# A graph network layer: the 0/1 matrices of the group that TensorE picks are made by ScalarE in two operations instead of by VectorE in one

**Trace summary.** The page is one execution under the profiler, slowest core; times in us unless marked ns, Lnnn a source line. Parts: engine busy times, 40 slices in busy tenths (PEclk is TensorE's granted clock), DMA queues, the critical chain, the costliest instruction groups (busy, mean ns, idle before and its releaser), DMA issues.

```text
span 995.6 us, 18624 instructions
## 1 busy us (share of the span) xinstructions
PE 876.5 (88%) x5002; PEld 580.0 (58%) x5002; DVE 549.6 (55%) x1371; ACT 297.1 (30%) x543; POOL 744.0 (75%) x787
## 2 busy tenths in 40 slices
PE   4665499999999999999999999999999878887786
PEld 3565366666666665565566556666666545555454
DVE  5864355555555565555555555555555544544443
ACT  4873222332223222222222222222322222222222
POOL 7777777777777777777777777777777777777773
PEclk9986599999999999999999999999999999999999
DMA  9558655555555555555555455555555444444431
GB/s 231 166 181 223 183 148 140 136 136 139 139 141 135 137 146 137 135 137 138 135 135 132 136 130 132 139 138 141 136 136 139 130 122 121 122 122 122 119 87 35
DMA packets 116920, 137.75 MB, mean 138 GB/s; under 512 B 51692, under 2 KB 75168, under 8 KB 116627
## 3 DMA queue, kind: packets, MB, share of 16 engines
q1 hardware_dynamic: 78920, 77.47, 28.9%
q0 software_dynamic: 24896, 51.04, 21.1%
q10 hardware_dynamic: 13000, 8.05, 2.8%
HBM read 123.83 MB, written 15.82 MB: 140 GB/s over the span
## 4 chain that ended last, share of the span: by engine, by line
POOL 31%; PE 25%; issue 16%; DMA 14%; ACT 7%; DVE 5%; ACTq 2%; SPq 1%; POOLq 0%; DVEq 0%
POOL G L369 18%; POOL x_sb L369 13%; PE bank L708 9%; DMA out_dram<-res 7%; PE bank L694 5%; PE bank L722 5%; ACT H L600 5%; PE bank L702 4%; DMA p_planes<-p_part 2%; DMA G<-q_table,idx_all 1%; DMA G<-in_x_dram,idx_all 1%; ACTq L246 1%; DVE onehot L876 1%; DVE res L904 1%; DVE t_win L900 1%
## 5 line engine op out<-in xcount | busy, mean ns | idle before, releaser
L369 POOL DMA_INDIRECT G<-q_table,idx_all x452 | 431.8, 955 | 137.8 <-issue 134.5
L893 DVE TENSOR_TENSOR_SCAN S<-rowbuf,S,bank 128x512 f32<-128x512 bf16 x195 | 249.5, 1279 | 381.0 <-PE bank L708 379.3
L369 POOL DMA_INDIRECT x_sb<-q_table,idx_all x284 | 271.0, 954 | 86.6 <-issue 84.1
L600 ACT ACTIVATE H<-bank,b_col 128x512 f32<-128x512 f32 x196 | 134.7, 687 | 643.6 <-PE bank L694 352.6
L722 PEld LDWEIGHTS bank<-ST,L 128*42 128x42 f32 x1568 | 160.9, 118 | 150.3 <-ACT ST L606 147.3
L708 PE MATMUL bank<-H,w_sb 128*128 128x512 f32 x392 | 223.1, 651 | 23.8 <-ACT H L600 0.3
L722 PE MATMUL bank<-ST,L 128*42 128x129 f32 x1568 | 212.4, 277 | 0.7 <-ACT ST L606 0.7
L694 PE MATMUL bank<-ident,G 128*128 128x128 f32 x988 | 141.8, 287 | 25.3 <-DMA G<-q_table,idx_all 25.1
L694 PEld LDWEIGHTS bank<-ident,G 128*128 128x128 f32 x988 | 125.1, 194 | 61.7 <-DMA G<-q_table,idx_all 31.5
L714 PE MATMUL bank<-ident,S 128*128 128x128 f32 x784 | 118.9, 275 | 0.0
L708 PEld LDWEIGHTS bank<-H,w_sb 128*128 128x128 f32 x392 | 59.2, 190 | 99.5 <-ACT H L600 99.5
(11 more groups left out here) (91 smaller groups left out, 350.1 us busy)
## 6 DMA issues: line engine op xcount, KB each, us to landing
rowbuf<-rows_dram SPq DMA_DIRECT2D x196, 256.0 KB
G<-q_table,idx_all POOLq DMA_INDIRECT x452
p_win<-p_planes SPq DMA_DIRECT2D x196, 31.5 KB
x_sb<-q_table,idx_all POOLq DMA_INDIRECT x284
x_win<-in_x_dram SPq DMA_DIRECT2D x196, 21.0 KB
out_dram<-res ACTq DMA_DIRECT2D x194, 21.0 KB
p_planes<-p_part SPq DMA_DIRECT2D x12, 336.0 KB
out_dram<-in_x_dram ACTq DMA_DIRECT2D x1, 3125.0 KB, 14.0
```

Source lines behind the costliest of these rows:

```text
L369: pool.indirect_dma_start(edge_rows(g, t), None, q_table[:, :], idx_of(g * GT + t)).then_inc(signal, 16)
L600: act.activation(H[:, g % 2, :], q_bank(g)[:, :], ACT.Relu, bias=b1_col[:, :]).then_inc(S_["h_done"], 1)
L893: dve.tensor_tensor_scan(S[:, k, :], rowbuf[:, g % AHEAD, 1, :], M_ps[:, :], initial, ALU.add, ALU.max).then_inc(S_["scan_done"], 1)
```

**Timings so far.**

| | before |
|---|---|
| median of 3 runs | 998.72 us (998.41 to 998.9) |
| the profiled execution | 997.44 us, its span 995.6 us |
| TensorE busy | 876.5 us, 88% of the span |
| GpSimd busy | 744.0 us, 75% |
| VectorE busy | 549.6 us, 55% |
| ScalarE busy | 297.1 us, 30% |
| granted TensorE clock, mean | 0.969 of full speed |

**Computes.**

```
h = max(layernorm(x), 0)                      # x: 6250 nodes x 128
feat = [h[dst], h[src] - h[dst]]              # 100000 edges, sorted by dst
m = relu(feat @ W1 + b1) @ W2 + b2            # W1: 256x128, W2: 128x128
out = segment_max(m, dst), 0 where no edge    # 6250 x 128
return x + out
```

**Modification.**

`equal_block` moves from VectorE to ScalarE. VectorE made a matrix in one operation, (src - 128b) == row. ScalarE makes it in two, Abs(src - node) and then, in place, Relu(1 - that), with a semaphore between them; both operands are whole numbers, so the result is 0 or 1. In a step ScalarE does it after `hidden`, `evacuate` and the store; VectorE did it last. Set-up gets one iota on GpSimd and two small operations on VectorE.

```diff
--- before.py
+++ after.py
@@ -89,6 +89,9 @@
         iota_win = sb("iota_win", [P, 1], f32)
         iota_free_i = sb("iota_free_i", [P, WN], i32)
         iota_free1 = sb("iota_free1", [P, WN], f32)
+        node_i = sb("node_i", [P, NBLK], i32)
+        minus_node = sb("minus_node", [P, NBLK], f32)
+        one_col = sb("one_col", [P, 1], f32)
         eps_col = sb("eps_col", [P, 1], f32)
         w1_sb = sb("w1_sb", [P, 2, F], f32)
         w1_diff = sb("w1_diff", [P, F], f32)
@@ -173,7 +176,7 @@
             px_done gi_done h_done m_done scan_done onehot_done tr_done st_evac L_done L_merge_done sel_done fin_done res_done
             out_stored released
             slow_v slow_store slow_idx slow_gather slow_scatter slow_zero slow_table slow_rows slow_raw raw_ready
-            pg_stored pg_src_in pg_zero pg_ready pg_equal pg_block slow_pg
+            pg_stored pg_src_in pg_zero pg_ready pg_equal pg_apart pg_block slow_pg
             """.split()}
         gathered = [sem(f"gathered{c}") for c in range(RING)]
         win_in = [sem(f"win_in{c}") for c in range(AHEAD)]
@@ -336,6 +339,7 @@
             pool.memset(ident[:, :], 0.0).then_inc(S_["pool_init"], 1)
             pool.iota(iota_part_i[:, :], pattern=[[0, 1]], base=0, channel_multiplier=1).then_inc(S_["pool_init"], 1)
             pool.iota(iota_free_i[:, :], pattern=[[1, WN]], base=1, channel_multiplier=0).then_inc(S_["pool_init"], 1)
+            pool.iota(node_i[:, :], pattern=[[P, NBLK]], base=0, channel_multiplier=1).then_inc(S_["pool_init"], 1)
             pool.wait_ge(S_["pool_init"], 2)
             pool.affine_select(out=ident[:, :], in_=ident[:, :], compare_op=ALU.not_equal, fill=1.0, base=0,
                                pattern=[[-1, P]], channel_multiplier=1).then_inc(S_["ident_ready"], 1)
@@ -606,6 +610,18 @@
                 act.activation(ST[:, g % 2, :, 0:F], ST_ps[:, :].rearrange("p (t f) -> p t f", f=F),
                                ACT.Copy).then_inc(S_["st_evac"], 1)
 
+            def equal_block(b):
+
+                n = nodes_in(b)
+                if b == 0:
+                    act.wait_ge(S_["pg_src_in"], 16)
+                    act.wait_ge(S_["pg_zero"], 3)
+                wait(act, "pg_block", b - 1)
+                act.activation(pg_onehot[0:n, b % 2, :], pg_src_all[0:n, :], ACT.Abs, bias=minus_node[0:n, b:b + 1]).then_inc(S_["pg_apart"], 1)
+                act.wait_ge(S_["pg_apart"], b + 1)
+                act.activation(pg_onehot[0:n, b % 2, :], pg_onehot[0:n, b % 2, :], ACT.Relu, bias=one_col[0:n, :], scale=-1.0
+                               ).then_inc(S_["pg_equal"], 1)
+
             act.wait_ge(S_["base_c_ready"], 1)
             act.wait_ge(S_["x_copied"], 16)
             for s in range(NG + 1):
@@ -615,6 +631,8 @@
                     evacuate(s - 1)
                 if 2 <= s < NG:
                     store_window(act, s - 2)
+                if PG_STEP <= s + 1 < PG_STEP + NBLK:
+                    equal_block(s + 1 - PG_STEP)
 
         @block.tensor
         def _(pe):
@@ -920,16 +938,11 @@
                                   rel_merge[:, :].rearrange("p (t o) -> p t o", o=1).to_broadcast([P, GT, WN]),
                                   ALU.is_equal).then_inc(S_["L_merge_done"], 1)
 
-            def equal_block(b):
-                n = nodes_in(b)
-                if b == 0:
-                    dve.wait_ge(S_["pg_src_in"], 16)
-                wait(dve, "pg_block", b - 1)
-                dve.tensor_scalar(pg_onehot[0:n, b % 2, :], pg_src_all[0:n, :], float(-b * P), iota_part[0:n, 0:1],
-                                  ALU.add, ALU.is_equal).then_inc(S_["pg_equal"], 1)
-
             q_table_stored(dve)
             dve.memset(pg_wide, 0.0).then_inc(S_["pg_zero"], 1)
+            dve.wait_ge(S_["pool_init"], 5)
+            dve.memset(one_col[:, :], 1.0).then_inc(S_["pg_zero"], 1)
+            dve.tensor_scalar(minus_node[:, :], node_i[:, :], -1.0, None, ALU.mult).then_inc(S_["pg_zero"], 1)
             one_hot(0)
             one_hot(1)
             for s in range(NG + 1):
@@ -942,8 +955,6 @@
                     finish(s - 1)
                 if s == NG - 30:
                     merge_columns()
-                if PG_STEP <= s + 1 < PG_STEP + NBLK:
-                    equal_block(s + 1 - PG_STEP)
 
 
 _INS = ['x', 'src', 'dst', 'L0_gnn_W1', 'L0_gnn_b1', 'L0_gnn_W2', 'L0_gnn_b2']
```

**Forecast.** GpSimd, issuing one gather after another, was taken to set the time. Removing the comparison was to save 5.4 us by the mean gather or 5.8 us by single gathers, for 993.2 us, 0.55% faster, range 991.8 to 995.4.

**Outcome.** The kernel now needs 0.54% less time.

| | before | after |
|---|---|---|
| median | 998.57 us (998.06 to 999.53, 6 runs) | 993.12 us (992.42 to 994.28, 6 runs) |
| span of the profiled execution | 995.6 us | 991.1 us |
| VectorE busy | 549.6 us | 528.9 us |
| ScalarE busy | 297.1 us | 367.6 us |
| GpSimd busy | 744.0 us | 739.2 us |

The ratio is 0.9946, 95% interval [0.9936, 0.9957]: 0.54% faster, 5.45 us by the medians.

What follows compares the result with a forecast made beforehand.

Steps and rivals of the forecast that it cites:

- GpSimd sets the end, and what its gathers lose anywhere comes out there: Whole kernel: GpSimd's gather issue sets the time; TensorE reaches that limit from about 790 us, so earlier gains come out.
- The size, 5.4 us by the mean gather and 5.8 us by 20 long ones: Gathers from 362 to 597 us: without the comparison, 185 x 0.029 = 5.4 us or 20 x 0.29 = 5.8 us gained.
- The fit on ScalarE: ScalarE, 461.9 to 464.8 us: two operations of 0.69 us, some 0.2 us between, need 1.6 us of 2.9 us.
- The strongest way to the other side: ScalarE's operations hold one gather by 0.29 us in each of 49 steps, 14.2 us more, 1007 us; slower given 0.05.

**Why the prediction was right.**

The main cause: while VectorE made a 0/1 matrix in one comparison with its input and output in SBUF, the on-chip memory of all tiles but TensorE's banks (0.47 us, 128x512 f32), a gather that GpSimd was issuing could be held until the comparison was done. 21 of the 49 comparisons made a gather 1.18 to 1.25 us long instead of 0.94, 6.0 us together, and GpSimd's gathers set the end. The change took that comparison away. Adding it back to the changed kernel with an output that nothing reads took the time from 993.12 to 998.62 us, the level of before (998.57 us, and 999.22 us when it ran again beside the experiments); keeping the work on VectorE as a comparison of two tensors, one of them in PSUM, the memory of the banks, gave 992.97 us. So the gain came from taking the old operation off the gathers, and did not need the move to ScalarE.

- **GpSimd sets the end, and what its gathers lose anywhere comes out there.** This held in each run. Of the spans, 995.6, 991.1, 991.8, 996.9, 997.3 and 1015.3 us, every one ends 18.2 to 18.3 us after the start of the same late gather (at 977.39, 972.91, 973.52, 978.59, 979.10 and 997.11 us). That TensorE meets this limit late, from about 790 us on, held in the trace of before: of the 35.5 us that it waited for gathers, 32.6 us lie between 790 and 985 us. VectorE's busy time is no guide: with the comparison against PSUM VectorE works longer than before, and the kernel is as fast as with ScalarE.
- **The size, 5.4 us by the mean gather and 5.8 us by 20 long ones.** The medians differ by 5.45 us, and the long gathers are 21, with one of 1.18 us. In the two profiles only 4.5 us are seen; the profiled execution of before, 997.44 us, was 1.1 us faster than the median. In the stretch the stream gained 5.7 us: the gather that started at 361.5 us before started 1.0 us later after, and that of 603.5 us started 4.7 us earlier. The 1.0 us had been lost by 120 us, where gathers meet other operations of VectorE (three, at 84, 108 and 110 us, took 1.20, 1.19 and 1.37 us; before, one took 1.06 us at 104 us). As far as the runs show it isn't the change's doing: the gather that started at 119.97 us before and at 121.22 us after started at 122.12 us in the kernel before with the comparison made twice, which has none of the new set-up. That the forecast came within 0.1 us of the median is in part luck, as in the six profiles this gather starts anywhere from 119.97 to 122.12 us.
- **The fit on ScalarE.** The estimate was 1.6 us for the pair of operations, in a gap of 2.9 us. The pair took 2 x 0.722 us and 0.04 us between them, 1.48 us; the 0.2 us put between them was a guess that no row of before showed, and too much. The step of TensorE stayed at 4.86 us (its matmuls of L726 start at 461.85 and 466.71 us).
- **The strongest way to the other side**, that ScalarE's operations hold a gather too, once in each of the 49 steps, for 1007 us, fell: of all gathers in the stretch of the 98 operations one took 1.07 us, and the others 0.94 to 1.01 us.

What a comparison holds is narrowed by two runs that differ in one operand's place. A comparison of two tensors, 0.67 us long, left all gathers of the stretch under 1.05 us with one input in PSUM (992.97 us), and made ten of them long, up to 1.54 us, with both in SBUF (998.39 us). The Trainium skill, page "SBUF — State Buffer", section "Who interferes with whom", has VectorE and GpSimd share one read and one write port of SBUF, which an operation of VectorE holds if it runs in a mode that uses both ports, or, the read port, if it has two inputs in SBUF. The traces agree for the comparison of two tensors, by the 1.51 to 1.54 us of nine gathers beside two inputs in SBUF and the 946 ns of the mean gather beside one. The Trainium skill lists `tensor_scalar`, the old comparison's kind, in the same section of that page among the operations that can use both ports; here it made 512 results in 0.47 us, against 0.67 us of the comparison of two tensors. That fits such a mode, but no run made the old comparison outside it, so what the old comparison itself holds is argued and not shown.

**What to carry to other kernels.**

Where GpSimd's gathers set the end, look for long ones among them (1.2 us among 0.94) and for the VectorE operation that overlaps each; GpSimd's busy share, 75% before and after, shows nothing of it. The cure need not be another engine: a comparison of two tensors with one of them in PSUM freed the gathers as well as ScalarE did, 992.97 against 993.12 us, for 49 x 0.67 = 33 us of VectorE's time instead of 49 x 1.48 = 73 us of ScalarE's.

**What the runs showed of the hardware.**

- In the stretch of the 49 matrices, these comparisons held a gather only at two moments, and it went on when VectorE was done. The early one lies about 0.12 us after the gather's start: a comparison that ended 0.43 us into it made it 0.31 us longer, one that ended at 0.72 us 0.59 us, a pair that ended at 0.68 us 0.56 us. The late one lies about 0.81 us after its start: one that ended at 1.10 us made it 0.29 us longer, a pair that ended at 1.24 us 0.43 us. Between the two the old comparison ran beside a gather and neither was longer (begun 0.31 us into it: 0.47 and 0.94 us), and one that began 0.82 us into a gather left it at 0.94 us. The Trainium skill, page "SBUF — State Buffer", section "Who interferes with whom", has the one that issues first get the ports for its whole instruction; in these traces a gather does not keep the comparison begun 0.31 us into it from its 0.47 us, and the measurement decides.
- The comparison of two inputs in SBUF held gathers at the early moment alone: begun 0.30 us into a gather, and running until 0.98 us, it left it at 0.95 us. That fits a gather that reads SBUF early and writes it late; no run tried reading and writing apart.
- That 2 in 5 comparisons met a gather's moments fits a pattern that locks itself: five steps of 4.86 us (24.3 us) are 19 gathers of 1.247 us and two losses of 0.29 us (24.3 us), so the same two positions, 0.05 us ahead of a gather and 0.63 us into one, came back every five steps. No run changed the length of the step to try it.
- Not every comparison of VectorE holds a gather, and the wait can fall on VectorE. Outside the stretch, from 135 to 980 us of the kernel before, the bf16 comparison of each step (L876, 0.33 us) lengthened none: no gather beside which it began took more than 0.95 us. The 26 of them that began 0.51 to 0.65 us into a gather took 0.41 to 0.55 us and all ended 1.05 to 1.07 us into it, while the gather took 0.94 or 0.95 us. Why the f32 comparison begun 0.63 us into a gather makes the gather wait, and this one waits itself, no run tried.

```profile
623.52 0.95 POOL L369 DMA_INDIRECT G<-q_table,idx_all  x1 [0.30 <-issue]
624.07 0.52 DVE L876 TENSOR_SCALAR onehot<-rowbuf,iota_win 126x512 bf16<-126x512 bf16 x1
```
